# Key and value loads of a fused attention and feed-forward kernel, issued by ScalarE instead of SyncE

## The diff under test

The function that loads a block of keys and values, its wait for the free buffer (and, for a block of the group being worked on, for its stores), and its place in the order of steps are moved from SyncE's program to ScalarE's. In ScalarE's order the load stands behind the exps of the batch and ahead of the evictions and the exps that follow.

```diff
@@ prog_sp
-            def load_kv(r):
-                g, pr, c = chunks[4 * r]
-                b = c // 4
-                if b == g:
-                    stored_wait(e, ("k", g, pr))
-                    stored_wait(e, ("v", g, pr // 4))
-                if r >= NB:
-                    e.wait_ge(t_pv, 4 * (r - NB) + 4)
-                e.dma_start(s_kv[r % NB][:], d_kv[pr, b]).then_inc(m_kv[r % NB], 16)
...
-                elif s[0] == "kvload":          (in steps_q and in steps_a)
-                    load_kv(s[1])
@@ prog_act
+            def load_kv(r):
+                g, pr, c = chunks[4 * r]
+                b = c // 4
+                if b == g:
+                    stored_wait(e, ("k", g, pr))
+                    stored_wait(e, ("v", g, pr // 4))
+                if r >= NB:
+                    e.wait_ge(t_pv, 4 * (r - NB) + 4)
+                e.dma_start(s_kv[r % NB][:], d_kv[pr, b]).then_inc(m_kv[r % NB], 16)
...
+                elif s[0] == "kvload":          (in steps_q and in steps_a)
+                    load_kv(s[1])
```

More of the change, by code:

```diff
@@ L857, in prog_sp @@
                     store(qjobs[s[1]])
-                elif s[0] == "kvload":
-                    load_kv(s[1])
             for s in steps_a:
@@ L1556, in prog_act @@
                     rstd(ln_no[s[1]])
+                elif s[0] == "kvload":
+                    load_kv(s[1])
                 elif s[0] == "ln1b":
```

## The program it belongs to

```python
h = layernorm(x)
q, k, v = h @ Wq.T + bq, h @ Wk.T + bk, h @ Wv.T + bv     # 16 heads of 64
attn = softmax(where(causal, q @ k.T / 8, -inf)) @ v
x = x + layernorm(attn @ Wo.T + bo)
W1q, W2q = quantize(W1), quantize(W2)                      # to -1, 0, 1 by the mean of |W|
h = relu(layernorm(x) @ W1q.T + b1)                        # 4096 wide
x = x + layernorm(h @ W2q.T + b2)
```

## Baseline

| | |
|---|---|
| median of 3 runs | 2068.3 us (2064.73 to 2074.59) |
| profiled execution | 2075.43 us, its slowest core's span 2073.6 us |
| spans of the 8 cores | 2027.7 to 2073.6 us |
| TensorE matmul busy | 1958.4 us, 94% |
| ScalarE busy | 1349.2 us, 65% |
| VectorE busy | 1089.4 us, 53% |
| block loads, s_kv from KV | 288 of 260.0 KB, median 3.5 us from issue to landing |

### Profiler output for the unedited kernel

The page is one execution under the profiler, slowest core; times in us unless marked ns, Lnnn a source line. Parts: engine busy times, 40 slices in busy tenths (PEclk is TensorE's granted clock), DMA queues, the critical chain, the costliest instruction groups (busy, mean ns, idle before and its releaser), DMA issues.

```text
span 2073.6 us, 47988 instructions; the slowest of 8 cores (2027.7 to 2073.6 us)
## 1 busy us (share of the span) xinstructions
PE 1958.4 (94%) x16791; PEld 990.8 (48%) x16791; DVE 1089.4 (53%) x1787; ACT 1349.2 (65%) x1632; POOL 194.2 (9%) x358
## 2 busy tenths in 40 slices
PE   6999999999847999999999999999999999999997
PEld 2433445545423555555555555555555554444443
DVE  4465755557746877564444444354434533544515
ACT  2655887878735778777787877877877774122130
POOL 1110111112211210000000000000000000111000
PEclk9999999999978999999999999999999999999999
DMA  8799899899999766546534553456345533434221
GB/s 276 218 248 234 260 243 254 240 227 289 262 167 260 247 178 154 138 120 155 136 111 129 149 129 114 124 154 134 112 130 143 130 115 105 127 112 123 81 67 61
DMA packets 256150, 344.93 MB, mean 166 GB/s; under 512 B 140977, under 2 KB 167601, under 8 KB 255922
## 3 DMA queue, kind: packets, MB, share of 16 engines
q1 hardware_dynamic: 205170, 157.82, 33.6%
q0 software_dynamic: 50752, 184.06, 28.6%
HBM read 250.84 MB, written 68.42 MB: 154 GB/s over the span
## 4 chain that ended last, share of the span: by engine, by line
PE 78%; DVE 6%; issue 5%; SPq 5%; ACT 4%; DMA 2%; DVEq 0%; ACTq 0%
PE pF L1146 17%; PE pS L1066 12%; PE pO L1086 11%; PE pF L1162 10%; PE pF L997 5%; PE pS L1146 5%; PE pF L1140 4%; PE pS L1162 3%; PE pF L991 3%; ACT s_PT L1593 3%; PE pF L1171 3%; PE pS L997 2%; SPq L884 2%; SPq L891 1%; PE pS L991 1%
## 5 line engine op out<-in xcount | busy, mean ns | idle before, releaser
L1593 ACT ACTIVATE s_PT<-pS,s_cneg 128x1024 bf16<-128x1024 f32 (+3 forms) x1152 | 1138.2, 1040 | 327.4 <-PE pS L1066 324.9
L1086 PEld LDWEIGHTS pO<-s_kv,s_PT 128*128 128x128 bf16 x8448 | 337.1, 97 | 158.8 <-issue 27.1
L1146 PE MATMUL pF<-s_ln3T,s_w1r 128*128 128x512 bf16 x1576 | 383.6, 381 | 2.8 <-DMA s_ln3T<-s_ln 1.3
L1086 PE MATMUL pO<-s_kv,s_PT 128*128 128x65 bf16 x8448 | 353.8, 193 | 19.1 <-DVE s_ot L1320 16.4
L1066 PE MATMUL pS<-s_q,s_kv 64*128 64x512 bf16 (+3 forms) x1920 | 292.8, 371 | 33.8 <-DMA s_kv<-KV 20.2
L1146 PEld LDWEIGHTS pF<-s_ln3T,s_w1r 128*128 128x128 fp8e4 x1576 | 138.6, 98 | 200.0 <-issue 61.7
L1438 DVE TENSOR_SCALAR s_hT<-pF,s_b1T 128x512 bf16<-128x512 f32 x170 | 127.3, 749 | 187.5 <-PE pF L1146 186.7
L1518 ACT ACTIVATE s_rstd<-s_st,s_eps 128x1 f32<-128x1 f32 x128 | 37.7, 294 | 256.9 <-DVE s_st L1196 256.6
L1162 PE MATMUL pF<-s_w2q,s_hT 128*128 128x512 fp8e4 x640 | 154.2, 380 | 0.0
L1066 PEld LDWEIGHTS pS<-s_q,s_kv 64*128 64x128 bf16 x1920 | 93.7, 93 | 91.2 <-issue 52.6
L908 POOL DMA_DIRECT2D s_gbuf<-w x128 | 72.5, 567 | 517.2 <-DVE s_gcol L1227 259.1
(11 more groups left out here) (143 smaller groups left out, 1884.8 us busy)
## 6 DMA issues: line engine op xcount, KB each, us to landing
s_kv<-KV SPq DMA_DIRECT2D x288, 260.0 KB, 3.5
s_gbuf<-w POOLq DMA_DIRECT2D x128, 512.0 KB, 6.5
s_w1r<-W1Q POOLq DMA_DIRECT2D x64, 512.0 KB, 4.8
s_xb<-x SPq DMA_DIRECT2D x32, 512.0 KB, 7.4
s_xr<-x POOLq DMA_DIRECT2D x32, 512.0 KB, 5.7
X<-s_z POOLq DMA_DIRECT2D x32, 512.0 KB, 4.3
s_tb<-X POOLq DMA_DIRECT2D x32, 512.0 KB, 6.6
y<-s_y POOLq DMA_DIRECT2D x26, 512.0 KB, 3.2
```

Of the source, the lines that this page charges most:

```text
L1086: m = e.matmul(pO[par][:, t * 128:t * 128 + 65], s_PT[n % 4][:, par * 512 + t * 128:par * 512 + (t + 1) * 128], kv[:, vo:vo + 65], start=( ...
L1146: m = e.matmul(bank, w1[:, (fc % 4) * 1024 + k * 128:(fc % 4) * 1024 + (k + 1) * 128], s_ln3T[:, k * 512:(k + 1) * 512], start=(k == 0), s ...
L1593: e.activation(hv(s_PT[n % 4][:])[:, :, lo:512], hv(pS[n % 2][:])[:, :, lo:512], AF.Exp, bias=s_cneg[:, pr:pr + 1], scale=0.125).then_inc( ...
```

## On the chip

Run time went up by 1.4%.

| | before | after |
|---|---|---|
| median | 2066.5 us (2051.1 to 2074.6, 4 runs) | 2093.7 us (2089.3 to 2096.4, 4 runs) |
| ratio | | 1.0142, 95% interval 1.0098 to 1.0186 |
| spans of the cores, profiled execution | 2027.7 to 2073.6 us | 2064.2 to 2091.7 us |

The change made the kernel slower by 1.4%; 2048 us, a gain of 20 us, had been predicted, with a range up to 2074 us. In some executions the cores of one die run at a lower granted clock and take longer; every time and span in this document is of the other executions.

The account below looks back on a forecast made before the run. The prediction took TensorE to bound the kernel from slice 17 on, with gains only in SyncE's jam. Its terms, -17, -5, -2 and +4, summed to -20 us: 2048 us, range 2018 to 2074.

Parts of the forecast that it names:

- TensorE bounds the steady part and no matmul there waits for a load: From slice 17 on: TensorE 99% busy, no matmul waiting for keys and values, each batch of two key chunks about 2.6 us.
- Moving the loads saves 17 of the 20.2 us for which TensorE waited on them: Near 545 to 660 us, where SyncE's queue is jammed: most of TensorE's 20.2 us wait for loads goes, -17 us.
- 5 us more from the clock: In the slices with TensorE's load waits, its clock fell to 0.7 or 0.8; it then stays up, -5 us.
- SyncE gains 2 us, having less to issue: In SyncE's queue: less to issue ahead of its transposes and attention stores, -2 us.
- The 16.4 us of TensorE's waits for s_ot belong to SyncE's store of the attention output behind a transpose, and mostly stay: TensorE's 16.4 us of waits for s_ot come from SyncE's attention output store behind a transpose and mostly stay.
- The issue nearly fits into ScalarE's gap of 0.52 us, 0.02 us a load, 4 us in all: On ScalarE before its next exp: 288 issues of about 0.32 us nearly fit 0.52 us idle; 0.02 us a load, +4 us.
- The strongest way to the other side, 2090 us: an issue on ScalarE held for microseconds, or 0.2 us more than the gap: ScalarE issues held for microseconds, or 0.2 us over the gap in some 200 loads, delay exps: 2090 us; slower 0.13.

## Afterwards

### Why the prediction was wrong: the loads' wait went, and longer waits for weights took its place

**The main cause.** The change made two losses of about equal size, each shown by a run in which it stands alone: in the jam, loads of weights came later, and TensorE waited for them by way of VectorE; and elsewhere each issue of a load delayed an exp of ScalarE.

The first is in the jam, from the 250th to the 352nd of ScalarE's 1152 exps, about 490 to 650 us, where weight loads of GpSimd, transposes, stores and block loads keep the DMA engines busy (share 0.9 to 1.0 in the slices of the page). With only the 40 block loads of the jam moved to ScalarE the mean of the cores' spans rose by 12.6 us. The loads no longer stood behind transposes and stores, and TensorE's waits for s_kv, the buffers of these loads, fell from 4.6 to 1.2 us a core. But the slabs of weights that GpSimd loads for VectorE to quantize now landed 13.3 us after their issue on the mean, instead of 9.6 to 10.2 us with the jam's loads on SyncE. VectorE, which takes its steps in one order, stood 36 us idle for them instead of 11 to 14, and TensorE's results waited behind those steps to be moved out of PSUM: TensorE's waits for VectorE's writes to s_stK, the buffer of projected keys and queries, rose from 7.6 to 18.5 us. Counting all of TensorE's waits in which the engine it waited for was itself idle for a slab gives 18.6 us with these 40 loads on ScalarE and 18.9 us in the full change, 11.9 us with them on GpSimd (whose mean span rose by 5.9 us), and 4.4 to 5.0 us in the three kernels that leave them on SyncE: the order of the losses.

Late stores, which stand behind the transposes in SyncE's queue, were a small part of it: counted in the same way they make 0.04 us with the 40 loads moved and 1.3 us in the full change. Nor was it the transposes directly: the ten of the jam held SyncE's queue for 70 us instead of 39 to 47, but TensorE waited 0.9 us a core for what they bring (1.7 in the full change), 1.0 before.

That it takes the traffic of the jam was shown by cutting the weight loads of that stretch to an eighth of their bytes. VectorE then waited for no slab, the same move of the 40 loads cost nothing there (the jam took 137.4 us with it and 137.3 us without), and the transposes held SyncE 15 us in both.

The second is the issue in ScalarE's order. With all loads but the jam's on ScalarE the mean span rose by 12.7 us, of which about 9 us lie between exps 400 and 1000, much the same in all cores (9 to 11 us). With a wait put at the same places of ScalarE's order and the loads left on SyncE, these exps took no longer (789.7 against 789.8 us), so it is the issue of 0.33 us, which starts when the PV matmuls end and puts off the exp by 0.1 us. In the full change exps 400 to 1000, with 150 loads, took 7.6 us more: 0.05 us a load.

**Step by step.**

- *TensorE bounds the steady part and no matmul there waits for a load*: right.
- *Moving the loads saves 17 of the 20.2 us for which TensorE waited on them*: wrong, the step that turned the sign. The wait did vanish, but it was treated as if nothing would take its place. Here the DMA engines were busy all through, so loads that were issued sooner made other transfers later, and one of those, the weights, was what VectorE and behind it TensorE needed next: from 500 to 740 us all waits of TensorE together rose from 26.8 to 46.7 us a core. The size was wrong as well: 20.2 us was the slowest core's, and the mean over the cores was 4.6 us.
- *5 us more from the clock*: wrong. The granted clock stayed low for longer: between exps 336 and 352 the lower of its two levels, 1.2 GHz, stood for 8 us before and 20 us after on the mean of the cores, behind the longer stalls.
- *SyncE gains 2 us, having less to issue*: wrong. Its loads were gone, but the ten transposes held it 25 us longer in the full change (63.8 against 38.8 us).
- *The 16.4 us of TensorE's waits for s_ot belong to SyncE's store of the attention output behind a transpose, and mostly stay*: misread. In the longest of them, 14.2 us, VectorE stood idle for a slab of weights for 12.5 us and wrote s_ot right after quantizing it. It is this kind of wait that grew with the change, at other places of VectorE's order: on the mean the one for s_ot was 5.3 us a core before and 2.9 us after, while the one for s_stK went from 7.6 to 20.3 us. The prediction had no term for the weights.
- *The issue nearly fits into ScalarE's gap of 0.52 us, 0.02 us a load, 4 us in all*: the mechanism was right, the size was not. It measured 0.05 us a load in the steady part, and 12.7 us for the 248 loads outside the jam. Even at 0.02 us the 288 loads would have made 5.8 us, not 4. The issue is shorter than the gap, but it starts in the gap's midst, after the PV matmuls, so that its end and not its length counts.
- *The strongest way to the other side, 2090 us: an issue on ScalarE held for microseconds, or 0.2 us more than the gap*: its time nearly came out (2093.7), but by luck. In the slowest core the longest of ScalarE's 288 issues took 0.36 us, what an issue cost was 0.05 and not 0.2 us, and the rest of the loss came by way of the weights.

The Trainium skill says in "DMA: Bandwidth & Descriptors", section "Issuing engines are not separate DMA queues", that DMAs started from different engines run on the same 16 DMA engines and interleave, so that a second issuing engine saves only issue time. The runs agree: in the full change the loads of the jam landed no sooner after their issue (11.0 us on the mean, 9.3 before), and a 256-byte packet of the transposes took 54 ns instead of 40.

The same page of the Trainium skill, section "Queues, rings and completion order", says that each DMA engine takes turns between the queues that have work, a packet at a time. By it a third queue would take turns from the other two. That can't be the whole: with the jam's loads in GpSimd's queue, and so no third queue, the transposes were held as long. The turns themselves are shown by no run here.

**What stays open.** With the jam's loads on GpSimd, behind its own, the transposes were held as long (73 us), yet the mean span rose by 5.9 us instead of 12.6. VectorE waited 31 us for slabs, but TensorE stood behind it for 11.9 us only, 6.7 us less than with the loads on ScalarE; why less of it reached TensorE was not separated. The 40 issues on ScalarE themselves could be 2 us of the difference of the spans, by an estimate from the 0.05 us above. Nor is it known which transfer holds up which on the busy engines. The runs with short weight loads relieve the DMA engines and shorten the late transfers at once. In one core, with the 40 loads on ScalarE, all queues together moved only 64 GB/s from 630 to 650 us, while 1166 packets of the transposes took 305 ns each on the mean (18 ns at the median); a slab in flight then took 33 us to land. Nor is it settled why the steady part took 799.1 us with the jam's loads on SyncE but 797.4 us with all loads on ScalarE.

### What to carry to other kernels

Before moving a DMA to another queue, look at the DMA engines' share in the stretch where the wait is: if they are full, the move may only change who is late, so list every other transfer in flight there and which engine needs it next. Follow a wait to its root: one that ends with VectorE writing a buffer may be VectorE standing behind something else in its order, here a load of weights. Look up when the buffer itself came free before blaming its store. Read such a wait on all cores, and not on the slowest one alone, whose waits are the extreme ones. An issue placed in a busy engine's order costs by where it starts: behind a semaphore just ahead of the critical instruction even 0.33 us in a gap of 0.52 us shows.

### What the runs showed of the hardware that was not expected

- The issue of a transpose held its queue for 1.3 us at the median and 3.3 us at most with the DMA engines relieved, and for up to 20 us with them full, and a plain load on SyncE for up to 7.9 us, while issues of plain loads on ScalarE in the same stretch took 0.33 us, at most 0.4 us in any core.
- The times in the steady part of the kernel before repeat to 0.2 us over the cores, while the jam varied between 144 and 183 us over the eight cores of one execution; the spans less that stretch agree to 7 us.
- The same 13312 packets of 256 bytes took 28 to 54 ns each on the mean, by what else the DMA engines had to carry; the median in a stretch where the mean was 305 ns was 18 ns, so a few long ones make the mean.
